# Cross-attention and a quantized feed-forward on one core: a new order of the stages on all engines, other tenants in four PSUM banks, and 72 unread products on TensorE

## The chip, the cores and the metric

The kernel runs on one core of a Trainium2 chip. The metric is the device time of one execution in microseconds (us); less is better. Engines are named as in the profile: PE is TensorE (PEld its weight loads), DVE VectorE, ACT ScalarE, POOL GpSimd, SP SyncE (which here only issues transfers). "ACTq" and the like are the parts of an engine that issue transfers.

## The reference

For each of 32 batches, a 128 x 128 block of x attends to 128 keys with 16 heads of width 8, and a feed-forward with ternary weights follows. Both halves add to x.

```python
def _L0_xattn_ref(memory, query, b, seq_len):
    k_mem, v_mem = jnp.split(memory, 2, axis=2)            # (32, 128, 128) each
    Q = _split_heads(query, 16) * 8 ** (-0.5)
    logits = jnp.einsum('bhqd,bhkd->bhqk', Q, _split_heads(k_mem, 16)) + b
    valid = (jnp.arange(S)[None, :] < seq_len[:, 0:1]).astype(jnp.float32)
    logits = logits + MASK_VALUE * (1.0 - valid)[:, None, None, :]
    weights = jax.nn.softmax(logits, axis=-1)
    return merge_heads(jnp.einsum('bhqk,bhkd->bhqd', weights, _split_heads(v_mem, 16)))

def _L0_ffn_ref(x, w_gate, w_up, w_down):                  # 128 -> 512 -> 128
    # _bitlinear: x rounded to 255 levels by the peak of its row, w to -1, 0, 1 by its mean size
    gate = jax.nn.silu(_bitlinear(x, w_gate))
    up = _bitlinear(x, w_up)
    return _bitlinear(gate * up, w_down)

x = x + _L0_xattn_ref(ctx_2048, _layernorm(x), L0_xattn_b, itok_Bx1_68_817)
x = x + _L0_ffn_ref(_layernorm(x), w_gate, w_up, w_down)
```

## The kernel before

One batch is one tile of 128 rows, and each engine runs a software pipeline by hand: in step s it calls its stages in a fixed order, each for the batch s plus the number beside it in `step`, and semaphores order the engines among each other. For a batch, TensorE transposes q (spread apart by heads, four blocks) and k, multiplies the scores of 16 heads into four PSUM banks, sums the weighted values, turns the sums back, then transposes the quantized row, multiplies gate and up, transposes h and multiplies down. ScalarE copies each transpose out of PSUM and does the exponential of the scores ("probs") and the tanh of the gate; VectorE does both layer norms' statistics, the attention's division and addition, the row peaks, silu, the product h and the last addition; GpSimd normalizes q, rounds and places the values. The scores hold four of the eight PSUM banks, one batch at a time; the other four banks are shared by several stages each, so a stage also waits until the reader of the bank's former tenant is through. All of x and of the context comes in by five pairs of transfers of growing size (2, 2, 4, 8 and 16 batches), the weights by the queue of ScalarE. A second path, run per head under a flag that is computed at the end, is not taken with these inputs.

Of the kernel before, what the change touches and what calls it, by code (L numbers as in the profile page):

```python
# [30 lines left out]
Q_TURN_AFTER_HQ = -9  # L55
HQ_AFTER_Q_TURN = 8
K_TURN_AFTER_GATE = -6
XQ_AFTER_K_TURN = 5
XQ_AFTER_GATE = -1
SUM_AFTER_TURN = -1  # L60
TURN_AFTER_SUM = 0
UP_AFTER_DOWN = -3
DOWN_AFTER_UP = 2
# [58 lines left out]
def attention_feed_forward(nc, x, ctx, seq_len, key_bias, w_gate, w_up, w_down, out):  # L122
# [10 lines left out]
    with ExitStack() as stack:  # L133
# [59 lines left out]
        neg2 = sb("neg2", [128, 2, 1])  # L193
# [74 lines left out]
        stats2_done, mean2_done, neg2_done, vare2_done, rstd2_done = sem("stats2_done"), sem("mean2_done"), sem("neg2_done"), sem("vare2_done"), sem("rstd2_done")  # L268
# [91 lines left out]
        def _(pool):  # L360
# [29 lines left out]

            def rstd1_of(t, k):

                n = 1 if t.shift else 2
                first = t.side(k - 1, 4)
                pool.wait_ge(eps_made, 1)
                pool.wait_ge(mean1_done, t.count(k))
                pool.tensor_tensor(vare1[:, 0:n], mean1[:, first:first + n, 1:2].rearrange("p b o -> p (b o)"),
                                   eps_all[:, t.pair_at(k)], ALU.add).then_inc(vare1_done, n)
                pool.wait_ge(vare1_done, t.count(k))
                pool.tensor_tensor(rstd1[:, first:first + n], vare1[:, 0:n], half_power[:, 0:n], ALU.pow).then_inc(rstd1_done, n)  # L400

            def q_norm(t, k):

                p, p4 = t.side(k), t.side(k, 4)
                pool.wait_ge(neg1_done, t.count(k))
                pool.wait_ge(rstd1_done, t.count(k))
                if t.has(k - 2):
                    pool.wait_ge(q_turned, t.count(k - 2))
                else:
# [3 lines left out]
                                   neg1[:, p4:p4 + 1], rstd1[:, p4:p4 + 1], ALU.add, ALU.mult).then_inc(q_done, 1)  # L413
# [10 lines left out]
            def rstd2_of(t, k):  # L424

                p = t.side(k)
                pool.wait_ge(mean2_done, t.count(k))
                pool.tensor_tensor(vare2[:, p, :], mean2[:, p, 1:2], eps_col[:, :], ALU.add).then_inc(vare2_done, 1)
                pool.wait_ge(vare2_done, t.count(k))
# [40 lines left out]
            run(step, 12)  # L470
# [11 lines left out]
            def batch(t, b):  # L482
                for stage in (rstd1_of, rstd2_of, x_round, h_round):
# [5 lines left out]
        def _(act):  # L489
# [22 lines left out]
            def w_out(j, into):  # L512

                act.wait_ge(minus_made, 1)
                act.wait_ge(w_turned[j], 1)
                act.activation(into, ups[:, :], ACT.Sign, bias=minus_round[:, :]).then_inc(w_ready[j], 1)

            def w_out_gate():
                w_out(GATE, w_gateT[:, :])

            def w_out_up():
                w_out(UP, w_upT[:, :])

            def w_out_down():
                w_out(DOWN, w_downT[:, :, :].rearrange("p c d -> p (c d)"))

            def w_columns_out():

                act.wait_ge(w_columned, 1)
                act.activation(w_columns[:, :], ups[:, 0:D], ACT.Copy).then_inc(w_columns_ready, 1)  # L530
# [9 lines left out]
            def q_out(t, k):  # L540
# [5 lines left out]
                act.activation(qT[:, p, :], turned[:, :], ACT.Copy).then_inc(qT_done, 1)  # L546
# [36 lines left out]
            def hqT_out(t, k):  # L583
# [5 lines left out]
                act.activation(hqT[:, p, :, :].rearrange("p c s -> p (c s)").bitcast(F32), turned[:, 0:256], ACT.Copy).then_inc(hqT_done, 1)  # L589

            w_sum_gate()
            w_sum_up()

            def step(t):
                t.run(k_out, -1)
                t.once(w_columns_out, 7)
                t.once(w_sum_down, 1)
                t.run(hqT_out, -9)
                t.run(xqT_out, -6)
                t.run(weigh, -2)  # L600
                t.run(tanh_of, -6)
                t.run(q_out, 0)
                t.run(sums_of, -3)
                t.once(w_out_gate, 3)
                t.once(w_out_up, 5)
                t.once(w_out_down, 6)

            run(step, 9)
# [30 lines left out]
        def _(pe):  # L639
            def w_total_of():  # L640
# [3 lines left out]
                pe.matmul(ups[:, 0:3], ones[:, :], w_sum[:, :], start=True, stop=True).then_inc(w_total, 1)  # L644

            def w_turn(j):

                pe.wait_ge(w_meaned, 1)
                pe.wait_ge(w_scaled[j], 1)
                for c in range(NC):  # L650
                    last = pe.transpose(ups[:, c * 128:(c + 1) * 128], w_raw[:, j, c * 128:(c + 1) * 128], ident_f[:, :])  # L651
                last.then_inc(w_turned[j], 1)

            def w_turn_gate():
                w_turn(GATE)

            def w_turn_up():
                pe.wait_ge(w_ready[GATE], 1)
                w_turn(UP)

            def w_turn_down():
                pe.wait_ge(w_ready[UP], 1)
                w_turn(DOWN)

            def w_column_sums():

                pe.wait_ge(halves_made, 3)
                pe.wait_ge(w_ready[DOWN], 1)
                for c in range(NC):
                    last = pe.matmul(ups[:, 0:D], ones_h[:, :], w_downT[:, c, :], start=(c == 0), stop=(c == NC - 1))  # L670
# [8 lines left out]
            def q_turn(t, k):  # L679
# [3 lines left out]
                if t.has(k - 1):  # L683
                    pe.wait_ge(qT_done, t.count(k - 1))
                if t.has(k + Q_TURN_AFTER_HQ):
                    pe.wait_ge(hqT_done, t.count(k + Q_TURN_AFTER_HQ))
                for j in range(PLACES):
                    last = pe.transpose(turned[:, 128 * j:128 * (j + 1)], q_apart[:, p, 128 * j:128 * (j + 1)], ident_f[:, :])  # L688
                last.then_inc(q_turned, 1)

            def k_turn(t, k):

                if t.has(k - 1):
                    pe.wait_ge(kT_done, t.count(k - 1))
                else:
                    pe.wait_ge(idents, 1)
                if t.has(k + K_TURN_AFTER_GATE):
                    pe.wait_ge(silu_done, t.count(k + K_TURN_AFTER_GATE))
                arrived(pe, ctx_in, t, k)
                pe.transpose(k_ps, row(ctx_all, t, k)[:, 0:D], ident_f[:, :]).then_inc(k_turned, 1)  # L700

            def score(t, k):

                p = t.side(k)
                pe.wait_ge(kT_done, t.count(k))
                pe.wait_ge(qT_done, t.count(k))
                if t.has(k - 1):
                    pe.wait_ge(weighed, t.count(k - 1))
# [405 lines left out]
```

## Time and profile before

| | before |
|---|---|
| time, median of 3 runs | 190.23 us (188.56 to 190.28) |
| the profiled execution, its span | 189.2 us |
| PE busy | 145.8 us (77%) |
| DVE busy | 145.7 us (77%) |
| ACT busy | 135.5 us (72%) |
| POOL busy | 108.2 us (57%) |
| chain that ended last | PE 69%, ACT 10%, issue 7%, DVE 6%, DMA 4% |
| first scores product / last one starts | 12.79 / 158.78 us |
| one scores product of 8 instructions, at 12.79 and at 101.71 us | 2.09 and 1.14 us |
| bn_stats and bn_aggr of one batch on DVE, by the timeline | 0.28 and 0.17 us |

The page records one execution, whose span is 189.2 us; the times are those of whole runs. "Busy" counts instructions in work, so an engine at 77% of the span can be nearly full in the middle and idle in the fill and the drain. In the timeline each line is an instruction or several merged ones: start, duration, engine, line of the kernel, operation, what it writes and reads, and in square brackets how long the engine had been idle before it and what released it.

### The profile page before, as it was taken

The page shows a single profiled execution, that of the slowest core. Times are in us where ns is not written, and L with a number is a line of the kernel's source. Part 1 is how long each engine was busy: PE and PEld are TensorE (multiplying, and loading weights), DVE is VectorE, ACT ScalarE, POOL GpSimd, SP SyncE. Part 2 cuts the span into 40 slices and gives each one's busy share as a digit, 9 for nine tenths or more (in the row PEclk, how much of TensorE's full clock was granted, in tenths as well). Part 3 has the DMA queues.
Part 4 walks back from the last instruction along what each step waited for, and adds up shares of the span by engine and source line. Part 5 has one row for each costly group of instructions (what it writes and reads, how often), then busy time and mean ns, then how long its engine had stood idle before and what let it go on. Part 6 is the DMA issues. An engine that isn't in the chain of part 4 may idle for free.

```text
span 189.2 us, 6135 instructions
## 1 busy us (share of the span) xinstructions
PE 145.8 (77%) x1878; PEld 92.6 (49%) x1907; DVE 145.7 (77%) x709; ACT 135.5 (72%) x235; POOL 108.2 (57%) x273
## 2 busy tenths in 40 slices
PE   0077987888888888888888888888888888674541
PEld 0043564445555555555555555555555554442231
DVE  2534056588898989899989898988888888999861
ACT  2255778888888888888888888888888887743210
POOL 5255336557676757676767676767675455555120
PEclk9999999999999999999999999999999999999555
DMA  1999950000000000000000000000000000000100
GB/s 40 300 321 325 326 192 2 5 0 3 16 17 14 17 16 17 16 19 16 14 17 14 19 14 17 16 21 14 17 14 17 16 17 17 14 16 17 31 14 28
DMA packets 12944, 9.59 MB, mean 51 GB/s; under 512 B 1008, under 2 KB 12272, under 8 KB 12912
## 3 DMA queue, kind: packets, MB, share of 16 engines
q1 hardware_dynamic: 11424, 8.39, 15.0%
q10 hardware_dynamic: 1488, 0.80, 1.5%
q8 instruction: 16, 0.26, 0.6%
q14 instruction: 16, 0.13, 0.2%
HBM read 7.09 MB, written 2.10 MB: 49 GB/s over the span
## 4 chain that ended last, share of the span: by engine, by line
PE 69%; ACT 10%; issue 7%; DVE 6%; DMA 4%; ACTq 1%; POOL 0%; DVEq 0%; POOLq 0%
PE scores L711 19%; PE outs L728 16%; PE turned L688 8%; PE gates L762 6%; PE turned L787 5%; PE gates L754 5%; ACT xqT L572 4%; DMA w_raw<-in_w_up 4%; PE ups L799 4%; ACT kT L538 4%; PE gates L700 3%; DVE silu_g L973 1%; ACT probs L555 1%; PE ups L800 1%; PE ups L651 1%
## 5 line engine op out<-in xcount | busy, mean ns | idle before, releaser
L555 ACT ACTIVATE probs<-scores,bias_all 128x2048 f32<-128x2048 f32 x32 | 62.8, 1963 | 0.0
L711 PE MATMUL scores<-qT,kT 32*128 32x512 f32 x256 | 38.4, 670 | 1.4 <-ACT probs L555 1.1
L728 PE MATMUL outs<-probs,v_ones 128*32 128x128 f32 x1024 | 34.6, 276 | 0.8 <-issue 0.8
L688 PE MATMUL turned<-ident_f,q_apart 128*128 128x128 f32 x128 | 21.2, 292 | 11.1 <-POOL q_apart L412 9.9
L456 POOL TENSOR_SCALAR hr<-h,h_fac 128x512 f32<-128x512 f32 x32 | 22.2, 692 | 11.5 <-issue 6.5
L438 POOL TENSOR_SCALAR xc<-x_all,neg 128x128 f32<-128x128 f32 x32 | 12.0, 376 | 29.1 <-DVE x_fac L966 27.9
L728 PEld LDWEIGHTS outs<-probs,v_ones 128*32 128x32 f32 x1024 | 26.1, 109 | 4.7 <-issue 2.0
L412 POOL TENSOR_SCALAR q_apart<-x_all,neg,rstd 128x128 f32<-128x128 f32 x32 | 14.3, 447 | 20.5 <-PE turned L688 19.8
L973 DVE SCALAR_TENSOR_TENSOR silu_g<-tanh_g,gates 128x512 f32<-128x512 f32 x32 | 21.9, 686 | 3.7 <-ACT tanh_g L581 1.9
L983 DVE SCALAR_TENSOR_TENSOR h<-ups,prod_s,silu_g 128x512 f32<-128x512 f32 x32 | 23.7, 741 | 0.0
L581 ACT ACTIVATE tanh_g<-gates,gate_s 128x512 f32<-128x512 f32 x32 | 22.1, 689 | 2.1 <-PE gates L762 2.1
L904 DVE RECIPROCAL denom_all<-outs 128x16 f32<-128x16 f32 x32 | 8.3, 258 | 19.2 <-PE outs L743 19.2
L688 PEld LDWEIGHTS turned<-ident_f,q_apart 128*128 128x128 f32 x128 | 17.1, 152 | 11.4 <-POOL q_apart L412 9.9
L538 ACT ACTIVATE kT<-gates 128x128 f32<-128x128 f32 x32 | 8.9, 278 | 18.5 <-PE gates L700 18.3
L989 DVE TENSOR_REDUCE h_peak<-h 128x1 f32<-128x512 f32 x32 | 21.7, 677 | 0.1
L762 PE MATMUL gates<-w_gateT,xqT 128*128 128x512 bf16 x31 | 12.3, 397 | 11.4 <-ACT xqT L572 11.4
L546 ACT ACTIVATE qT<-turned 128x512 f32<-128x512 f32 x32 | 19.4, 606 | 0.5 <-PE turned L688 0.5
L432 POOL TENSOR_TENSOR rstd<-vare,half_power 128x1 f32<-128x1 f32 x32 | 17.4, 543 | 2.5
L787 PEld LDWEIGHTS turned<-ident_h,hr 128*128 128x128 f16 x128 | 7.9, 102 | 19.7 <-issue 19.4
L589 ACT ACTIVATE hqT<-turned 128x256 f32<-128x256 f32 x32 | 12.2, 380 | 6.9 <-PE turned L787 6.8
L572 ACT ACTIVATE xqT<-gates 128x128 bf16<-128x128 f32 x32 | 8.9, 278 | 11.3 <-PE gates L754 11.3
L799 PE MATMUL ups<-w_downT,hqT 128*128 128x128 f16 x128 | 13.2, 229 | 4.8 <-DVE h L983 2.8
(89 smaller groups left out, 293.1 us busy)
## 6 DMA issues: line engine op xcount, KB each, us to landing
ctx_all<-in_ctx SPq DMA_DIRECT2D x1, 2048.0 KB, 15.2
result<-x_all SPq DMA_DIRECT2D x32, 64.0 KB, 1.5
ctx_all<-in_ctx SPq DMA_DIRECT2D x1, 1024.0 KB, 11.7
ctx_all<-in_ctx SPq DMA_DIRECT2D x2, 256.0 KB, 7.0
ctx_all<-in_ctx SPq DMA_DIRECT2D x1, 512.0 KB, 9.5
x_all<-in_x SPq DMA_DIRECT2D x1, 512.0 KB, 9.2
x_all<-in_x SPq DMA_DIRECT2D x2, 128.0 KB, 5.8
w_raw<-in_w_gate ACTq DMA_DIRECT2D x1, 256.0 KB, 6.8
```

Source lines behind the costliest of these rows:

```text
L456: pool.tensor_scalar(hr[:, p, :], h[:, p, :], h_fac[:, p, :], HALF_ROUND, ALU.mult, ALU.add).then_inc(hr_done, 1)
L546: act.activation(qT[:, p, :], turned[:, :], ACT.Copy).then_inc(qT_done, 1)
L555: act.activation(probs[:, p, :, :].rearrange("p h q -> p (h q)"), scores[:, :], ACT.Exp, bias=bias_all[:, t.at(k)], scale=SCALE).then_inc( ...
L581: act.activation(tanh_g[:, p, :], gates[:, :], ACT.Tanh, scale=gate_s[:, p, :]).then_inc(tanh_done, 1)
L688: last = pe.transpose(turned[:, 128 * j:128 * (j + 1)], q_apart[:, p, 128 * j:128 * (j + 1)], ident_f[:, :])
L711: last = pe.matmul(scores[:, 512 * g:512 * (g + 1)], kT[rows, p, :], qT[rows, p, :], start=True, stop=True)
L728: last = pe.matmul(sums_ps[32 * c:32 * (c + 1), 128 * r:128 * (r + 1)], pair[:, 32 * i:32 * (i + 1)], probs[:, p, 2 * (4 * r + c) + i, :], ...
L762: pe.matmul(gates[:, :], xqT[:, p, :], w_gateT[:, :], start=True, stop=True).then_inc(gated, 1)
L799: pe.matmul(down_ps, hqT[:, p, c, :], w_downT[:, c, :], start=(c == 0), stop=False)
L973: dve.scalar_tensor_tensor(silu_g[:, p, :], tanh_g[:, p, :], 1.0, gates[:, :], ALU.add, ALU.mult).then_inc(silu_done, 1)
L983: dve.scalar_tensor_tensor(h[:, p, :], ups[:, :], prod_s[:, p, :], silu_g[:, p, :], ALU.mult, ALU.mult).then_inc(h_done, 1)
L989: dve.tensor_reduce(h_peak[:, p, :], h[:, p, :], AX.X, ALU.max, apply_absolute_value=True).then_inc(h_peaked, 1)
```

## The change

All four engines get another order of their stages and other distances between them in batches. VectorE now takes the first statistics (`stats1_of`, `mean1_of`) 21 batches ahead of the attention's addition, with room for all 32 results. `neg_mean2` is gone; GpSimd forms the negated difference itself, and the sign is undone in `x_factor`. In PSUM, `ups` now also holds q's transposes (before: `turned`), `turned` holds the turned sums, k's transpose and the down product, and `outs` holds the sums and h's transposes; the waits that guard the banks follow from that. The weights' transposes go through `gates` and `outs` in place of `ups`. TensorE multiplies 56 products of 128 columns that nobody reads, ahead of its first transpose, and 8 more in each of its first two steps.

```diff
-        mean1 = sb("mean1", [128, 4, 2])
-        neg1 = sb("neg1", [128, 4])
+        mean1 = sb("mean1", [128, B, 2])
+        neg1 = sb("neg1", [128, B])
         vare1 = sb("vare1", [128, 2])
-        rstd1 = sb("rstd1", [128, 4])
+        rstd1 = sb("rstd1", [128, B])
...
         scores = bank("scores", 2048)
+        outs = bank("outs")
         turned = bank("turned")
-        outs = bank("outs")
         gates = bank("gates")
         ups = bank("ups")
-        turned_h = turned[:, :].bitcast(F16)
+        sums_ps = outs[:, 0:256]
+        hq_ps = outs[:, 256:512]
+        tokens_ps = turned[:, 0:256]
+        k_ps = turned[:, 256:384]
+        down_ps = turned[:, 384:512]
         xq_ps = gates[:, 0:128]
-        k_ps = gates[:, 128:256]
-        sums_ps = outs[:, 0:256]
-        tokens_ps = outs[:, 256:512]
-        down_ps = ups[:, 0:128]
+        q_ps = ups
...
             def xc_of(t, k):
                 p = t.side(k)
-                pool.wait_ge(neg2_done, t.count(k))
-                pool.tensor_scalar(xc[:, p, :], row(x_all, t, k), 1.0, neg2[:, p, :], ALU.mult, ALU.add).then_inc(xc_done, 1)
+                pool.wait_ge(mean2_done, t.count(k))
+                pool.tensor_scalar(xc[:, p, :], row(x_all, t, k), -1.0, mean2[:, p, 0:1], ALU.mult, ALU.add).then_inc(xc_done, 1)
...
             def step(t):
-                t.run(h_round, -12)
                 t.run(q_norm, -2)
-                t.once(w_scale_up, 5)
-                t.run(xc_of, -8)
-                t.run(x_round, -9)
+                t.run(v_beside_ones, -4)
+                t.run(x_round, -7)
+                t.run_pair(vare1_of, 0)
+                t.once(w_scale_gate, 4)
+                t.run(h_round, -9)
+                t.run(vare2_of, -6)
+                t.once(w_scale_down, 5)
+                t.once(w_scale_up, 4)
+                t.run(xc_of, -6)
                 t.run_pair(rstd1_of, 0)
-                t.run(rstd2_of, -8)
-                t.run(v_beside_ones, -6)
-                t.once(w_scale_gate, 6)
-                t.once(w_scale_down, 9)
-            run(step, 12)
+                t.run(rstd2_of, -6)
+            run(step, 9)
...
             def step(t):
-                t.run(k_out, -1)
-                t.once(w_columns_out, 7)
+                t.run(xqT_out, -5)
+                t.run(hqT_out, -7)
                 t.once(w_sum_down, 1)
-                t.run(hqT_out, -9)
-                t.run(xqT_out, -6)
-                t.run(weigh, -2)
-                t.run(tanh_of, -6)
+                t.once(w_sum_up, 1)
+                t.once(w_out_up, 4)
+                t.once(w_out_gate, 3)
                 t.run(q_out, 0)
-                t.run(sums_of, -3)
-                t.once(w_out_gate, 3)
-                t.once(w_out_up, 5)
-                t.once(w_out_down, 6)
-            run(step, 9)
+                t.once(w_columns_out, 6)
+                t.run(tanh_of, -5)
+                t.run(weigh, -1)
+                t.run(sums_of, -2)
+                t.run(k_out, 0)
+                t.once(w_out_down, 3)
+            run(step, 7)
...
             def q_turn(t, k):
                 p = t.side(k)
                 pe.wait_ge(q_done, t.count(k))
-                if t.has(k - 1):
+                if t.has(k - 6):
+                    pe.wait_ge(h_done, t.count(k - 6))
+                elif t.has(k - 1):
                     pe.wait_ge(qT_done, t.count(k - 1))
-                if t.has(k + Q_TURN_AFTER_HQ):
-                    pe.wait_ge(hqT_done, t.count(k + Q_TURN_AFTER_HQ))
-                for j in range(PLACES):
-                    last = pe.transpose(turned[:, 128 * j:128 * (j + 1)], q_apart[:, p, 128 * j:128 * (j + 1)], ident_f[:, :])
-                last.then_inc(q_turned, 1)
-            def k_turn(t, k):
-                if t.has(k - 1):
-                    pe.wait_ge(kT_done, t.count(k - 1))
                 else:
                     pe.wait_ge(idents, 1)
-                if t.has(k + K_TURN_AFTER_GATE):
-                    pe.wait_ge(silu_done, t.count(k + K_TURN_AFTER_GATE))
+                for j in range(PLACES):
+                    last = pe.transpose(q_ps[:, 128 * j:128 * (j + 1)], q_apart[:, p, 128 * j:128 * (j + 1)], ident_f[:, :])
+                last.then_inc(q_turned, 1)
+            def k_turn(t, k):
                 arrived(pe, ctx_in, t, k)
+                if t.has(k - 7):
+                    pe.wait_ge(finished, t.count(k - 7))
+                elif t.has(k - 3):
+                    pe.wait_ge(x1_done, t.count(k - 3))
+                elif t.has(k - 1):
+                    pe.wait_ge(kT_done, t.count(k - 1))
                 pe.transpose(k_ps, row(ctx_all, t, k)[:, 0:D], ident_f[:, :]).then_inc(k_turned, 1)
...
             def sum_keys(t, k):
                 p = t.side(k)
-                if t.has(k - 1):
-                    pe.wait_ge(sums_out, t.count(k - 1))
-                if t.has(k + SUM_AFTER_TURN):
-                    pe.wait_ge(x1_done, t.count(k + SUM_AFTER_TURN))
-                pe.wait_ge(v_set, t.count(k))
                 if not t.shift:
                     pe.wait_ge(weighed, t.count(k))
+                pe.wait_ge(v_set, t.count(k))
+                if t.has(k - 5):
+                    pe.wait_ge(hqT_done, t.count(k - 5))
+                elif t.has(k - 4):
+                    pe.wait_ge(w_columns_ready, 1)
+                elif t.has(k - 3):
+                    pe.wait_ge(sums_out, t.count(k - 1))
+                elif t.has(k - 2):
+                    pe.wait_ge(w_ready[UP], 1)
+                elif t.has(k - 1):
+                    pe.wait_ge(sums_out, t.count(k - 1))
+                else:
+                    pe.wait_ge(w_meaned, 1)
...
             def sums_turn(t, k):
                 p = t.side(k)
-                if t.has(k - 1):
-                    pe.wait_ge(x1_done, t.count(k - 1))
-                if t.has(k + TURN_AFTER_SUM):
-                    pe.wait_ge(sums_out, t.count(k + TURN_AFTER_SUM))
                 pe.wait_ge(sums_out, t.count(k))
+                if t.has(k + 2):
+                    pe.wait_ge(kT_done, t.count(k + 2))
+                elif t.has(k - 5):
+                    pe.wait_ge(finished, t.count(k - 5))
...
             def xq_turn(t, k):
                 p = t.side(k)
                 pe.wait_ge(xr_done, t.count(k))
-                if t.has(k + XQ_AFTER_GATE):
-                    pe.wait_ge(silu_done, t.count(k + XQ_AFTER_GATE))
-                if t.has(k + XQ_AFTER_K_TURN):
-                    pe.wait_ge(kT_done, t.count(k + XQ_AFTER_K_TURN))
+                if t.has(k - 1):
+                    pe.wait_ge(silu_done, t.count(k - 1))
+                else:
+                    pe.wait_ge(w_ready[DOWN], 1)
                 pe.transpose(xq_ps, xr[:, p, :], ident_f[:, :]).then_inc(xq_turned, 1)
...
+            def project_up(t, k):
+                p = t.side(k)
+                if t.has(k + 5):
+                    pe.wait_ge(qT_done, t.count(k + 5))
+                elif t.has(k - 1):
+                    pe.wait_ge(h_done, t.count(k - 1))
                 pe.wait_ge(xqT_done, t.count(k))
-                pe.matmul(gates[:, :], xqT[:, p, :], w_gateT[:, :], start=True, stop=True).then_inc(gated, 1)
-            def project_up(t, k):
-                p = t.side(k)
-                if t.has(k - 1):
-                    pe.wait_ge(h_done, t.count(k - 1))
-                else:
+                if not t.has(k - 1):
                     pe.wait_ge(w_ready[UP], 1)
-                    pe.wait_ge(w_columns_ready, 1)
-                if t.has(k + UP_AFTER_DOWN):
-                    pe.wait_ge(finished, t.count(k + UP_AFTER_DOWN))
-                pe.wait_ge(xqT_done, t.count(k))
                 pe.matmul(ups[:, :], xqT[:, p, :], w_upT[:, :], start=True, stop=True).then_inc(upped, 1)
...
             def hq_turn(t, k):
                 p = t.side(k)
                 pe.wait_ge(hr_done, t.count(k))
-                if t.has(k - 1):
+                if t.has(k + 4):
+                    pe.wait_ge(sums_out, t.count(k + 4))
+                elif t.has(k - 1):
                     pe.wait_ge(hqT_done, t.count(k - 1))
-                if t.has(k + HQ_AFTER_Q_TURN):
-                    pe.wait_ge(qT_done, t.count(k + HQ_AFTER_Q_TURN))
                 low = hr[:, p, :].bitcast(F16).rearrange("p (n two) -> p n two", two=2)[:, :, 0]
+                turned_h = hq_ps.bitcast(F16)
...
             def down(t, k):
                 p = t.side(k)
-                if t.has(k - 1):
+                pe.wait_ge(hqT_done, t.count(k))
+                if t.has(k + 4):
+                    pe.wait_ge(x1_done, t.count(k + 4))
+                elif t.has(k - 1):
                     pe.wait_ge(finished, t.count(k - 1))
-                if t.has(k + DOWN_AFTER_UP):
-                    pe.wait_ge(h_done, t.count(k + DOWN_AFTER_UP))
-                pe.wait_ge(hqT_done, t.count(k))
...
             def step(t):
-                t.once(w_turn_gate, 4)
-                t.once(w_turn_down, 7)
+                t.run(sums_turn, -4)
+                t.run(project_gate, -6)
                 t.run(score, -2)
-                t.run(hq_turn, -9)
+                t.run(project_up, -6)
+                t.once(w_total_of, 2)
+                t.run(down, -8)
+                t.once(w_turn_down, 4)
+                t.run(sum_keys, -3)
+                t.run(xq_turn, -5)
                 t.run(k_turn, -1)
-                t.once(w_column_sums, 7)
-                t.once(w_total_of, 2)
-                t.run(sums_turn, -4)
-                t.once(w_turn_up, 5)
-                t.run(project_up, -7)
-                t.run(xq_turn, -6)
-                t.run(project_gate, -6)
                 t.run(q_turn, 0)
-                t.run(down, -9)
-                t.run(sum_keys, -3)
-            run(step, 9)
+                t.once(between_first, 0)
+                t.once(between_first, 1)
+                t.once(w_turn_gate, 2)
+                t.once(w_turn_up, 4)
+                t.once(w_column_sums, 6)
+                t.run(hq_turn, -7)
+            def unread_products(n):
+                for _ in range(n):
+                    pe.matmul(scores[:, 0:128], ones_h[:, :], ident_h[:, :], start=True, stop=True)
+            def between_first():
+                unread_products(8)
+            pe.wait_ge(halves_made, 3)
+            unread_products(56)
+            run(step, 8)
...
-                if t.has(k - 4):
-                    dve.wait_ge(q_done, t.count(k - 4))
-                dve.bn_aggr(mean1[:, t.side(k, 4), :], stats1[:, t.side(k), :]).then_inc(mean1_done, 1)
+                dve.bn_aggr(mean1[:, t.side(k, B), :], stats1[:, t.side(k), :]).then_inc(mean1_done, 1)
...
                 dve.wait_ge(stats2_done, t.count(k))
+                if t.has(k - 2):
+                    dve.wait_ge(xc_done, t.count(k - 2))
                 dve.bn_aggr(mean2[:, p, :], stats2[:, p, :]).then_inc(mean2_done, 1)
-            def neg_mean2(t, k):
-                p = t.side(k)
-                dve.wait_ge(mean2_done, t.count(k))
-                if t.has(k - 2):
-                    dve.wait_ge(xc_done, t.count(k - 2))
-                dve.tensor_scalar(neg2[:, p, :], mean2[:, p, 0:1], -1.0, None, ALU.mult).then_inc(neg2_done, 1)
...
+            def out_scale(t, k):
+                p = t.side(k)
+                dve.wait_ge(h_amped, t.count(k))
                 dve.tensor_tensor(out_s[:, p, :], h_amp[:, p, :], w_mean[:, 2:3], ALU.mult).then_inc(out_s_done, 1)
...
             def step(t):
-                t.once(range_of, 43)
-                t.run(x_peak_of, -10)
+                t.run(silu_of, -24)
+                t.run(finish, -26)
+                t.run(mean2_of, -22)
+                t.run(h_product, -24)
+                t.once(w_scales, 4)
                 t.run(stats1_of, 0)
-                t.run(denom_of, -9)
-                t.run(h_factor, -13)
                 t.run(mean1_of, 0)
-                t.run(attn_of, -9)
-                t.run(h_product, -12)
-                t.run(x1_of, -9)
-                t.run(x_amp_of, -10)
-                t.run(h_peak_of, -12)
-                t.run(stats2_of, -9)
-                t.run(finish, -14)
-                t.run(mean2_of, -9)
-                t.once(w_scales, 5)
-                t.run(x_inv_of, -10)
+                t.run(x_peak_of, -22)
+                t.run(h_peak_of, -24)
+                t.run(prod_scale, -23)
+                t.run(x_amp_of, -22)
+                t.run(denom_of, -21)
+                t.run(h_amp_of, -24)
                 t.run_pair(neg_mean1, 0)
-                t.run(h_amp_of, -12)
-                t.run(neg_mean2, -9)
-                t.run(x_factor, -10)
-                t.run(silu_of, -11)
-            run(step, 14)
+                t.run(x_inv_of, -22)
+                t.run(attn_of, -21)
+                t.run(gate_scale, -22)
+                t.run(out_scale, -25)
+                t.run(x1_of, -21)
+                t.run(x_factor, -22)
+                t.run(h_factor, -24)
+                t.run(stats2_of, -21)
+                t.once(range_of, 55)
+            run(step, 26)
```

## Rows read from the trace of the kernel before

**Rows 1.** Timeline, the fill and one step: start us, us, engine, line, work [idle before].

```profile
24.77 0.29 DVE L916 TENSOR_TENSOR x_all<-x_all,outs 128x128 f32<-128x128 f32 x1
...
101.71 1.14 PE L711 MATMUL scores<-qT,kT 32*128 32x512 f32 x8
...
103.76 0.30 PE L754 MATMUL gates<-ident_f,xr 128*128 128x128 f32 x1 [0.24 <-ACT kT L538]
...
104.43 0.39 PE L762 MATMUL gates<-w_gateT,xqT 128*128 128x512 bf16 x1 [0.37 <-ACT xqT L572]
...
106.48 1.14 PE L711 MATMUL scores<-qT,kT 32*128 32x512 f32 x8
```

**Rows 2.** Windows: stretch and its length, busy us of each engine, clock, DMA.

```profile
100.00:150.00 50.00, 43.91 (x630) 29.03 (x638) 43.92 (x220) 42.65 (x73) 32.48 (x81) 1.00 0.06 16
```

**Rows 3.** The chain of waits that ended last, its end: start us, us, what.

```profile
158.78 1.14 PE scores L711 x8
...
184.55 0.59 PE ups L799 x4
```

More of the change, by code:

```diff
@@ L53 @@
 GATE, UP, DOWN = 0, 1, 2
[L55 to L63, printed above, removed]
 class Turn:
@@ L389, in w_scale_down, with vare1_of @@
                 w_scale(DOWN)
+            def vare1_of(t, k):
+                n = 1 if t.shift else 2
+                first = t.side(k - 1, B)
+                pool.wait_ge(mean1_done, t.count(k))
+                pool.wait_ge(eps_made, 1)
+                pool.tensor_tensor(vare1[:, 0:n], mean1[:, first:first + n, 1:2].rearrange("p b o -> p (b o)"),
+                                   eps_all[:, t.pair_at(k)], ALU.add).then_inc(vare1_done, n)
             def rstd1_of(t, k):
                 n = 1 if t.shift else 2
[L394 to L398, printed above, removed]
+                first = t.side(k - 1, B)
                 pool.wait_ge(vare1_done, t.count(k))
@@ L402, in q_norm @@
             def q_norm(t, k):
-                p, p4 = t.side(k), t.side(k, 4)
+                p, b = t.side(k), t.side(k, B)
+                pool.wait_ge(rstd1_done, t.count(k))
                 pool.wait_ge(neg1_done, t.count(k))
-                pool.wait_ge(rstd1_done, t.count(k))
                 if t.has(k - 2):
@@ L482, in batch @@
             def batch(t, b):
-                for stage in (rstd1_of, rstd2_of, x_round, h_round):
+                for stage in (vare1_of, rstd1_of, vare2_of, rstd2_of, x_round, h_round):
                     t.run(stage, 0)
@@ L545, in q_out @@
                     act.wait_ge(scored, t.count(k - 2))
-                act.activation(qT[:, p, :], turned[:, :], ACT.Copy).then_inc(qT_done, 1)
+                act.activation(qT[:, p, :], q_ps[:, :], ACT.Copy).then_inc(qT_done, 1)
             def weigh(t, k):
@@ L643, in w_total_of, with w_turn, w_turn_down @@
                 pe.wait_ge(w_summed, 3)
-                pe.matmul(ups[:, 0:3], ones[:, :], w_sum[:, :], start=True, stop=True).then_inc(w_total, 1)
-            def w_turn(j):
-                pe.wait_ge(w_meaned, 1)
+                pe.matmul(outs[:, 0:3], ones[:, :], w_sum[:, :], start=True, stop=True).then_inc(w_total, 1)
+            def w_turn(j, bank):
                 pe.wait_ge(w_scaled[j], 1)
                 for c in range(NC):
-                    last = pe.transpose(ups[:, c * 128:(c + 1) * 128], w_raw[:, j, c * 128:(c + 1) * 128], ident_f[:, :])
+                    last = pe.transpose(bank[:, c * 128:(c + 1) * 128], w_raw[:, j, c * 128:(c + 1) * 128], ident_f[:, :])
                 last.then_inc(w_turned[j], 1)
             def w_turn_gate():
-                w_turn(GATE)
+                w_turn(GATE, gates)
             def w_turn_up():
+                pe.wait_ge(sums_out, 2)
+                w_turn(UP, outs)
+            def w_turn_down():
                 pe.wait_ge(w_ready[GATE], 1)
[L659 to L663, printed above, removed]
+                w_turn(DOWN, gates)
             def w_column_sums():
+                pe.wait_ge(sums_out, 4)
+                pe.wait_ge(w_ready[DOWN], 1)
                 pe.wait_ge(halves_made, 3)
-                pe.wait_ge(w_ready[DOWN], 1)
                 for c in range(NC):
-                    last = pe.matmul(ups[:, 0:D], ones_h[:, :], w_downT[:, c, :], start=(c == 0), stop=(c == NC - 1))
+                    last = pe.matmul(outs[:, 0:D], ones_h[:, :], w_downT[:, c, :], start=(c == 0), stop=(c == NC - 1))
                 last.then_inc(w_columned, 1)
@@ L887, in mean1_of @@
                 dve.wait_ge(stats1_done, t.count(k))
-                if t.has(k - 4):
-                    dve.wait_ge(q_done, t.count(k - 4))
-                dve.bn_aggr(mean1[:, t.side(k, 4), :], stats1[:, t.side(k), :]).then_inc(mean1_done, 1)
+                dve.bn_aggr(mean1[:, t.side(k, B), :], stats1[:, t.side(k), :]).then_inc(mean1_done, 1)
             def neg_mean1(t, k):
-                first = t.side(k - 1, 4)
+                first = t.side(k - 1, B)
                 dve.wait_ge(mean1_done, t.count(k))
-                if t.has(k - 4):
-                    dve.wait_ge(q_done, t.count(k - 4))
                 dve.tensor_scalar(neg1[:, first:first + 2], mean1[:, first:first + 2, 0:1].rearrange("p b o -> p (b o)"),
@@ L955, in x_inv_of, with gate_scale @@
                 p = t.side(k)
+                dve.wait_ge(x_amped, t.count(k))
+                dve.reciprocal(x_inv[:, p, :], x_amp[:, p, :]).then_inc(x_inved, 1)
+            def gate_scale(t, k):
+                p = t.side(k)
+                dve.wait_ge(x_amped, t.count(k))
                 if not t.has(k - 1):
                     dve.wait_ge(w_consts, 2)
-                dve.wait_ge(x_amped, t.count(k))
-                dve.reciprocal(x_inv[:, p, :], x_amp[:, p, :]).then_inc(x_inved, 1)
                 dve.tensor_tensor(gate_s[:, p, :], x_amp[:, p, :], gate_c[:, :], ALU.mult).then_inc(scales_done, 1)
@@ L965, in x_factor, with prod_scale @@
                 dve.wait_ge(x_inved, t.count(k))
-                dve.scalar_tensor_tensor(x_fac[:, p, :], x_inv[:, p, :], QMAX, rstd2[:, p, :], ALU.mult, ALU.mult).then_inc(x_faced, 1)
+                dve.scalar_tensor_tensor(x_fac[:, p, :], x_inv[:, p, :], -QMAX, rstd2[:, p, :], ALU.mult, ALU.mult).then_inc(x_faced, 1)
+            def prod_scale(t, k):
+                p = t.side(k)
+                dve.wait_ge(x_amped, t.count(k))
                 dve.scalar_tensor_tensor(prod_s[:, p, :], x_amp[:, p, :], prod_c[:, :], x_amp[:, p, :], ALU.mult, ALU.mult).then_inc(prods_done, 1)
@@ L1001, in h_factor @@
                 dve.reciprocal(h_fac[:, p, :], h_amp[:, p, :]).then_inc(h_faced, 1)
+            def out_scale(t, k):
+                p = t.side(k)
+                dve.wait_ge(h_amped, t.count(k))
                 dve.tensor_tensor(out_s[:, p, :], h_amp[:, p, :], w_mean[:, 2:3], ALU.mult).then_inc(out_s_done, 1)
@@ L1088, in batch @@
                 heads_of(dve, b, head)
-                for stage in (denom_of, attn_of, x1_of, stats2_of, mean2_of, xc_whole, x_peak_of, x_amp_of, x_inv_of,
-                              x_factor, silu_of, h_product, h_peak_of, h_amp_of, h_factor, finish):
+                for stage in (denom_of, attn_of, x1_of, stats2_of, mean2_of, xc_whole, x_peak_of, x_amp_of, x_inv_of, gate_scale,
+                              x_factor, prod_scale, silu_of, h_product, h_peak_of, h_amp_of, h_factor, out_scale, finish):
                     t.run(stage, 0)
```

45 lines of the change are left out of this document (23 added, 22 removed).

## The prediction

> Between its fill and its drain the kernel repeats a step of 4.77 us: the score product of one batch starts at 101.71, that of the next at 106.48 [rows 1]. TensorE is busy 43.9 of 50 us there, VectorE 43.9, ScalarE 42.7 [rows 2], about 4.2, 4.2 and 4.1 us per step, so no engine fills the step. What stretches it is one round trip: the first transpose of the quantized rows at 103.76 is followed by its gate product at 104.43 only [rows 1], and about 0.4 us of that is a plain wait of TensorE on ScalarE's copy, with another 0.24 us ahead of the transpose.
>
> In the new order the transposes of k, q and h and the turned sums stand between that transpose and the gate product, over a microsecond of work, so I expect this wait to vanish. VectorE loses the negated mean, and its first statistics run 21 batches ahead and are gone for the last third. The next limits lie close: TensorE's own work, and a loop of the exponential (1.96), the copy of the sums behind it (0.4), which the transposes of h now wait for, then those, the turned sums, the gate and the next scores (1.9 together), near 4.4 us. I take 4.4 us.
>
> The fill should not shorten. The 72 products may let the first scores run sooner, but the fourth transpose of k now waits for the first attention addition, which stood at 24.77 [rows 1] and now comes behind 21 statistics whose last rows land near 22 us (an estimate from the queue's rates): about 25 again, the fourth score at 26.5. Then 28 steps of 4.4 reach the last score at 149.7 instead of 158.78 [rows 3]. From there to the last down product there were seven steps in 25.8 us [rows 3], now six: 22.1, and 4.6 to the end. Sum 176.4, as a run about 177.
>
> The strongest way to the other side: q's transposes now wait for the product of the same step; if VectorE reaches it late, behind finish, steps of 5.0 us end the kernel near 194.
>
> I predict 177 us, 169 to 186; faster 0.84, same 0.06, slower 0.10.

## The result and the profile after

| | before | after |
|---|---|---|
| time, median | 189.64 us (4 runs) | 179.82 us (4 runs, 179.78 to 179.99) |
| ratio to before, 95% interval | | 0.950 (0.9455 to 0.9549) |
| span of the profiled execution | 189.2 us | 178.2 us (its time 179.99) |
| fourth scores product starts | 26.20 us | 28.97 us |
| last scores product starts | 158.78 us | 153.20 us |
| last down product starts | 184.55 us | 173.58 us |

The change is 5.0% faster. The starts split the 11.0 us of span: the fill costs 2.8 us more up to the fourth scores product, the 28 steps from the fourth to the last take 124.2 us in place of 132.6 (8.4 less), and from there to the last down product 20.4 in place of 25.8 (5.4 less). In the two profiled executions the inputs did not land alike: the first statistics on VectorE start at 5.65 us after and at 6.91 before, so the fill as the kernel makes it costs some 4 us more, not 2.8 (an estimate: 2.8 + 1.3).

From the page of the kernel after: the span, each engine's busy time, the clock granted to TensorE in 40 slices, and the chain that ended last.

```profile
span 178.2 us, 6184 instructions
PE 150.4 (84%) x1949; PEld 94.4 (53%) x1979; DVE 151.7 (85%) x677; ACT 135.5 (76%) x235; POOL 107.1 (60%) x273
PEclk9999995899999999999999999999999999999955
PE 66%; DVE 13%; issue 11%; POOL 4%; DMA 2%; ACT 1%; DVEq 0%; POOLq 0%; ACTq 0%
```

The timeline of the kernel after, in the order of [rows 1]: the weights' mean, the last of the first statistics ahead of the first attention addition, that addition, the fourth scores product, an early wait, one step, and the last wait ahead of the last scores product.

```profile
13.06 0.16 DVE L870 TENSOR_SCALAR w_mean<-outs 128x3 f32<-128x3 f32 x1 [4.35 <-PE outs L622]
...
24.94 0.29 DVE L882 BATCH_NORM_STATS2 stats<-x_all 128x6 f32<-128x128 f32 x1
...
26.03 0.29 DVE L912 TENSOR_TENSOR x_all<-x_all,turned 128x128 f32<-128x128 f32 x1
26.46 0.45 PE L680 MATMUL turned<-ident_f,ctx_all 128*128 128x128 f32 x1 [4.50 <-DVE x_all L912]
28.97 2.09 PE L691 MATMUL scores<-qT,kT 32*128 32x512 f32 x8
...
37.84 0.40 PE L648 MATMUL outs<-w_downT,ones_h 128*128 128x128 f16 x4 [0.21 <-ACT sums_sb L542]
...
100.41 1.14 PE L691 MATMUL scores<-qT,kT 32*128 32x512 f32 x8
...
103.09 0.33 PE L742 MATMUL gates<-ident_f,xr 128*128 128x128 f32 x1
...
103.54 0.37 ACT L542 ACTIVATE sums_sb<-outs 128x256 f32<-128x256 f32 x1
...
103.95 0.29 ACT L550 ACTIVATE xqT<-gates 128x128 bf16<-128x128 f32 x1
104.02 0.24 PEld L775 LDWEIGHTS outs<-ident_h,hr 128*128 128x128 f16 x4 [0.23 <-issue]
104.05 0.38 PE L775 MATMUL outs<-ident_h,hr 128*128 128x128 f16 x4
...
104.27 0.39 PE L731 MATMUL turned<-ident_f,sums_sb 128*128 128x128 f32 x2
...
104.39 0.10 PEld L750 LDWEIGHTS gates<-w_gateT,xqT 128*128 128x128 bf16 x1
104.81 1.14 PE L691 MATMUL scores<-qT,kT 32*128 32x512 f32 x8
...
152.44 0.38 PE L775 MATMUL outs<-ident_h,hr 128*128 128x128 f16 x4 [0.52 <-ACT sums_sb L542]
```

The step is 4.40 us (100.41 to 104.81). The transpose of the quantized rows at 103.09 and the gate product (its matmul's record is missing here; its weights load at 104.39 stands for it) are now 1.3 us apart, with the transposes of k, q, h and the sums between, and the wait of TensorE on ScalarE's copy is gone. In the fill there is a new wait, 4.50 us ahead of 26.46, and behind it the scores product takes 2.09 us again.

Windows of the kernel after, with the row that answers to [rows 2] first; then the gap in the fill and what follows it, single steps, and the drain. Columns: stretch and length, busy us of PE, PEld, DVE, ACT, POOL (instructions), granted clock, DMA share, GB/s.

```profile
100.00:150.00 50.00, 48.08 (x650) 29.07 (x661) 47.40 (x211) 45.76 (x80) 34.48 (x88) 1.00 0.06 17
...
21.00:26.40 5.40, 0.97 (x32) 0.70 (x30) 4.24 (x22) 1.73 (x2) 0.00 (x0) 0.95 0.86 273
26.40:31.00 4.60, 4.54 (x21) 2.74 (x21) 3.04 (x16) 2.03 (x4) 2.53 (x9) 0.50 0.02 4
...
34.29:38.66 4.37, 4.01 (x54) 2.33 (x55) 4.05 (x18) 3.84 (x8) 2.11 (x6) 1.00 0.01 2
51.85:56.25 4.40, 4.25 (x58) 2.60 (x59) 4.30 (x22) 4.03 (x9) 3.11 (x9) 1.00 0.05 15
100.41:104.81 4.40, 4.24 (x59) 2.59 (x60) 4.07 (x18) 4.03 (x9) 3.29 (x8) 1.00 0.07 19
153.20:173.58 20.38, 11.97 (x141) 7.18 (x144) 19.68 (x82) 9.20 (x19) 8.74 (x19) 0.89 0.06 18
```

The same two kinds of stretch before the change, a step and the drain:

```profile
101.71:106.48 4.77, 4.16 (x63) 2.74 (x60) 4.30 (x24) 4.04 (x8) 2.81 (x7) 1.00 0.06 17
158.78:184.55 25.77, 15.89 (x159) 9.21 (x162) 22.40 (x96) 10.82 (x23) 11.38 (x26) 0.81 0.07 20
```

By the records, TensorE's idle time in a step went from 4.77 - 4.16 = 0.61 us to 4.40 - 4.24 = 0.16. Both numbers are too high, since the records of one product are mostly missing in each kernel: of the up product before (28 of 32 batches) and of the gate product after (30 of 32). The weights of the up product are loaded right ahead of the 0.24 us that stand idle before the transpose at 103.76:

```profile
103.25 0.10 PEld L775 LDWEIGHTS ups<-w_upT,xqT 128*128 128x128 bf16 x1
```

So a part of those 0.24 us is work. The 0.37 us ahead of the gate product are a wait in full. VectorE's busy time is 4.30 us in the step at 51.85, where first statistics still run beside it, and 4.07 at 100.41, where they have ended, and both steps take 4.40.

The end of the chain of waits after, as in [rows 3]:

```profile
153.20 1.18 PE scores L691 x8
...
173.58 0.59 PE turned L787 x4
```

### The profile page after: what moved, and what is told of

Read it like the earlier page. It is cut to its first block, busy times and chain, and to the rows that moved or that the text cites. A ratio compares the mean times of both kernels' runs of the same rounds, so it can differ in the third digit from the quotient of the medians.

```text
span 178.2 us, 6184 instructions
## 1 busy us (share of the span) xinstructions
PE 150.4 (84%) x1949; PEld 94.4 (53%) x1979; DVE 151.7 (85%) x677; ACT 135.5 (76%) x235; POOL 107.1 (60%) x273
## 4 chain that ended last, share of the span: by engine, by line
PE 66%; DVE 13%; issue 11%; POOL 4%; DMA 2%; ACT 1%; DVEq 0%; POOLq 0%; ACTq 0%
PE scores L691 20%; PE outs L716 14%; PE ups L668 8%; PE outs L775 6%; PE ups L762 4%; PE turned L731 4%; PE gates L742 3%; PE turned L787 3%; DVE stats L882 3%; DMA seq_i<-in_seq_len 2%; PE turned L680 2%; DVE mean L888 1%; DVE h L983 1%; DVE h_peak L989 1%; ACT sums_sb L542 1%
## 5 line engine op out<-in xcount | busy, mean ns | idle before, releaser
L423 POOL TENSOR_SCALAR xr<-xc,x_fac 128x128 f32<-128x128 f32 x32 | 11.8, 370 | 39.9 <-DVE h_fac L1001 19.6
L559 ACT ACTIVATE tanh_g<-gates,gate_s 128x512 f32<-128x512 f32 x32 | 22.1, 691 | 0.3
L668 PE MATMUL ups<-ident_f,q_apart 128*128 128x128 f32 x128 | 20.4, 283 | 0.5 <-DVE h L983 0.2
L567 ACT ACTIVATE hqT<-outs 128x256 f32<-128x256 f32 x32 | 12.3, 384 | 11.1 <-PE outs L775 11.1
L524 ACT ACTIVATE qT<-ups 128x512 f32<-128x512 f32 x32 | 19.0, 594 | 2.0 <-PE ups L668 2.0
L775 PE MATMUL outs<-ident_h,hr 128*128 128x128 f16 x128 | 12.7, 223 | 4.1 <-POOL hr L432 2.1
L668 PEld LDWEIGHTS ups<-ident_f,q_apart 128*128 128x128 f32 x128 | 14.0, 143 | 3.5 <-issue 1.1
L691 PEld LDWEIGHTS scores<-qT,kT 32*128 32x128 f32 x256 | 10.2, 186 | 9.8 <-issue 9.4
L787 PE MATMUL turned<-w_downT,hqT 128*128 128x128 f16 x128 | 12.8, 224 | 2.8 <-DVE x_all L912 1.5
L400 POOL TENSOR_TENSOR vare<-mean,eps_col 128x1 f32<-128x1 f32 x32 | 6.1, 192 | 13.7 <-DVE mean L928 12.2
L787 PEld LDWEIGHTS turned<-w_downT,hqT 128*128 128x128 f16 x128 | 9.7, 100 | 7.7 <-ACT hqT L567 3.3
```

The source lines that it names most:

```text
L524: act.activation(qT[:, p, :], q_ps[:, :], ACT.Copy).then_inc(qT_done, 1)
L559: act.activation(tanh_g[:, p, :], gates[:, :], ACT.Tanh, scale=gate_s[:, p, :]).then_inc(tanh_done, 1)
L668: last = pe.transpose(q_ps[:, 128 * j:128 * (j + 1)], q_apart[:, p, 128 * j:128 * (j + 1)], ident_f[:, :])
L691: last = pe.matmul(scores[:, 512 * g:512 * (g + 1)], kT[rows, p, :], qT[rows, p, :], start=True, stop=True)
L775: last = pe.transpose(turned_h[:, c * 128:(c + 1) * 128], low[:, c * 128:(c + 1) * 128], ident_h[:, :])
L787: pe.matmul(down_ps, hqT[:, p, c, :], w_downT[:, c, :], start=(c == 0), stop=False)
```

## The experiments

The first four ran on one chip in one series, where the kernel before took 191.38 us (median); the fifth ran beside a kernel before of 191.09 us. Ratios are to the kernel before of the same series. "Step" is the mean of the 28 steps from the fourth to the last scores product.

| | time, us | ratio (95%) | span | 4th scores product | step | last scores to last down product |
|---|---|---|---|---|---|---|
| before | 189.64 | 1 | 189.2 | 26.20 | 4.73 | 25.8 |
| the change | 179.82 | 0.950 (0.946 to 0.955) | 178.2 | 28.97 | 4.44 | 20.4 |
| row transpose back at the gate | 200.14 | 1.053 (1.042 to 1.063) | 198.2 | 29.68 | 5.07 | 21.9 |
| statistics 9 ahead | 174.43 | 0.916 (0.909 to 0.923) | 172.4 | 24.11 | 4.40 | 20.4 |
| gap filled | 178.80 | 0.938 (0.931 to 0.946) | 177.2 | 28.52 | 4.40 | 20.7 |
| without the 72 products | 181.39 | 0.953 (0.945 to 0.962) | 178.5 | 29.89 | 4.40 | 20.7 |
| before, with the 72 products | 189.47 | 0.995 (0.991 to 0.999) | 187.7 | 24.21 | 4.73 | 26.3 |

### The row transpose back at the gate product

```diff
             def step(t):
                 t.run(sums_turn, -4)
+                t.run(xq_turn, -6)
                 t.run(project_gate, -6)
...
-                t.run(xq_turn, -5)
```

> The changed kernel with one stage moved back: the transpose of the quantized rows stands directly ahead of the gate product of the same batch, so that TensorE waits for ScalarE's copy between the two as it did before the change. Theory (hiding this round trip is what shortened the step): the step grows from 4.40 by about 0.6 us to 4.9 to 5.0, and the kernel takes about 194 us. Rival (VectorE's relief shortened the step): it stays at 4.4 to 4.5 us, and the kernel takes 180 to 182.

Measured: 200.14 us, slower than before the change. From the timeline of one step, TensorE and its weight loads:

```profile
99.61 0.39 PE L731 MATMUL turned<-ident_f,sums_sb 128*128 128x128 f32 x2
...
99.83 0.27 PE L742 MATMUL gates<-ident_f,xr 128*128 128x128 f32 x1
...
100.47 0.10 PEld L750 LDWEIGHTS gates<-w_gateT,xqT 128*128 128x128 bf16 x1 [0.60 <-ACT xqT L550]
...
100.80 1.14 PE L691 MATMUL scores<-qT,kT 32*128 32x512 f32 x8 [0.69 <-ACT xqT L550]
```

The wait that came with it, from the list of waits of the same kernel (waiter, releaser: us in total, times, longest):

```profile
PE scores L691 <- ACT xqT L550: 19.3, 28, 0.7
```

The idle stretch is put down to the scores product because the gate product's record is missing. The wait itself is shorter than 0.69 us: the transpose ends at 100.10 and the gate's weights load at 100.47, which is 0.37 us as before the change; the gate product fills the rest. The stretch is there in 28 steps, and the step is 5.05 us in the steady part, 5.07 in the mean. From the turned sums to the scores TensorE takes 1.19 us (99.61 to 100.80) in place of 0.54 (104.27 to 104.81), and these 0.65 us are what the step grew by. VectorE's relief was left in place and did not help, so the rival falls. The run does not undo the change exactly: the step gets longer than the 4.77 us before, because here the transpose and the wait stand between the turned sums and the next scores. The expectation was 6 us short: it put 0.5 to 0.6 us on each step, and the step grew by 0.63 to 0.67, the drain by 1.5 more. The kernel before with this one transpose moved was not run.

### The statistics 9 batches ahead, as before

```diff
-                t.run(silu_of, -24)
-                t.run(finish, -26)
-                t.run(mean2_of, -22)
-                t.run(h_product, -24)
+                t.run(silu_of, -12)
+                t.run(finish, -14)
+                t.run(mean2_of, -10)
+                t.run(h_product, -12)
                 t.once(w_scales, 4)
                 t.run(stats1_of, 0)
...
-                t.run(denom_of, -21)
+                t.run(denom_of, -9)
...
-                t.once(range_of, 55)
-            run(step, 26)
+                t.once(range_of, 43)
+            run(step, 14)
```

All other stages of VectorE behind the attention move by the same 12.

> The changed kernel with VectorE's stages at their old distance: the statistics run 9 batches ahead of the attention addition in place of 21; the order within a step is kept. Theory (the order around TensorE's step makes the gain, and the 21 batches only cost time in the fill): the step stays at 4.40 us, the first attention addition comes near 20 us in place of 26.0, TensorE does not stand still for 4.5 us and its clock does not fall, the fourth scores product starts near 24 in place of 29.0, and the kernel takes about 174.5 us. Rival (VectorE's relief in the steady part makes the gain): the step grows to 4.6 to 4.7 us as long as statistics run beside it, some 11 steps more, which gives back 2.5 to 3.5 us: 177 to 178, and more if the step reaches 4.77.

Measured: 174.43 us, 5.4 us under the change itself; the intervals of the two ratios do not touch. Timeline:

```profile
20.49 0.29 DVE L912 TENSOR_TENSOR x_all<-x_all,turned 128x128 f32<-128x128 f32 x1
...
24.11 1.14 PE L691 MATMUL scores<-qT,kT 32*128 32x512 f32 x8
```

A window of it in which the first statistics run beside every step (columns as above):

```profile
50.00:100.00 50.00, 48.20 (x651) 29.00 (x661) 48.85 (x239) 45.69 (x80) 35.67 (x91) 1.00 0.06 17
```

The attention addition comes 5.5 us earlier than in the change, although the first statistics started 1.2 us later here (6.81 against 5.65); counted from the weights' mean it comes 6.90 us behind it (13.59 to 20.49) in place of 12.97 (13.06 to 26.03). No gap follows, the clock stays at 1.00 up to the drain, and the step is 4.40 us with the statistics beside it (VectorE busy 48.85 of 50 us). The 21 batches gave the steady part nothing and took 5 to 6 us in the fill.

### The gap filled with unread products

```diff
                 t.run(xq_turn, -5)
+                t.once(in_the_gap, 4)
                 t.run(k_turn, -1)
...
+            def in_the_gap():
+                pe.wait_ge(qT_done, 4)
+                for _ in range(72):
+                    pe.matmul(q_ps[:, 0:128], ones_h[:, :], ident_h[:, :], start=True, stop=True)
```

> The changed kernel with 72 more unread products in the gap of 4.5 us in which TensorE waits for the first attention addition (into the bank of q's transposes, behind the fourth copy of q and ahead of the fourth transpose of k). Theory: the gap stays, but the clock does not fall behind it; the transposes before the fourth scores product (1.2 us less) and the step from the fourth to the fifth (5.25 to 4.4) come back: about 177.8 us in place of 179.8. Rival: what follows the gap waits for VectorE anyway, and the time stays at 179.8 +- 0.4.

Measured: 178.80 us. TensorE's timeline:

```profile
22.62 4.19 PE L818 MATMUL ups<-ident_h,ones_h 128*128 128x128 f16 x72
27.19 0.30 PE L680 MATMUL turned<-ident_f,ctx_all 128*128 128x128 f32 x1 [0.37 <-DVE x_all L918]
...
28.52 1.14 PE L691 MATMUL scores<-qT,kT 32*128 32x512 f32 x8
...
32.89 1.14 PE L691 MATMUL scores<-qT,kT 32*128 32x512 f32 x8
```

The attention addition came at 26.75 here, 0.72 us later than in the change's own trace, since the inputs landed later in this series. Counted from it, the fifth scores product starts 6.1 us later in place of 8.3 (26.03 to 34.29): the fall of the clock cost 2.1 us, as expected. The times agree less sharply: the ratio is 0.938 in place of 0.950, and the two intervals just touch.

### Without the 72 products

```diff
-                t.once(between_first, 0)
-                t.once(between_first, 1)
...
-            pe.wait_ge(halves_made, 3)
-            unread_products(56)
             run(step, 8)
```

> The changed kernel without its 72 unread products. Theory: they do shorten the early part, for the first scores product then runs slow again (2.09 us as before, in place of 1.14), the sum of the weights' sizes and with it the whole queue of statistics on VectorE starts about 1.5 us later, and the first attention addition moves from 26.0 to about 27.5: 181.3 us in place of 179.8. Rival: the fill is set by the arrival of the last rows of x, and the products are worth nothing: 179.8 +- 0.3, with the first attention addition still at 26.0.

Measured: 181.39 us, but the runs spread from 180.27 to 182.03, the series is not that of the change, and the intervals of the two ratios overlap: by the times this is inconclusive. Timeline:

```profile
28.12 0.29 DVE L900 TENSOR_TENSOR x_all<-x_all,turned 128x128 f32<-128x128 f32 x1
...
28.55 0.30 PE L680 MATMUL turned<-ident_f,ctx_all 128*128 128x128 f32 x1 [3.29 <-DVE x_all L900]
...
29.89 1.14 PE L691 MATMUL scores<-qT,kT 32*128 32x512 f32 x8
34.26 1.14 PE L691 MATMUL scores<-qT,kT 32*128 32x512 f32 x8
```

The attention addition comes 1.4 us later than in the run with the gap filled (26.75, same series), near the 1.5 expected. But the gap is shorter, 3.29 us, and the scores product behind it takes 1.14 us, so that the fifth scores product starts at 34.26, where the change has it at 34.29, although VectorE's first statistics started 1.1 us later here (6.74 against 5.65), with the inputs. In the change as made, the products' gain is lost again in the gap.

### The kernel before with the 72 products alone

```diff
                 t.run(q_turn, 0)
+                t.once(between_first, 0)
+                t.once(between_first, 1)
...
+            pe.wait_ge(halves_made, 3)
+            unread_products(56)
             run(step, 9)
```

> The kernel before, with only the 72 unread products added, at the same places (56 ahead of the first transposes of q, 8 behind those of the first and of the second batch). Theory: there the products are worth about 2 us, for the first two scores products and the transposes around them (4.1 us of TensorE at 2.09 us each) run at the fast rate from the start, no 4.5 us gap follows in which the clock could fall again, and the step of 4.77 us stays: ratio to before 0.987, some 2 us of span. Rival: the landing of the inputs and weights sets the fill, and the ratio is 1.00 +- 0.003.

Measured: ratio 0.995 (0.991 to 0.999), 189.47 us; the span is 187.7. Timeline:

```profile
13.06 1.14 PE L711 MATMUL scores<-qT,kT 32*128 32x512 f32 x8
...
27.93 1.14 PE L711 MATMUL scores<-qT,kT 32*128 32x512 f32 x8
```

The fifth scores product starts 2.0 us earlier than before the change (27.93 against 29.92), as expected, and so does the last one (156.78 against 158.78); the drain is 0.5 us longer, and about 1 us (0.5%) is seen in the times. By the times the expected 0.987 lies outside the interval, and the rival's 1.00 +- 0.003 just overlaps it: the worth lies between the two. The products alone explain about a tenth of the 5%.

## Why the prediction was right, and where it was off

The kernel went from 189.64 to 179.82 us; 177 was predicted, with 169 to 186 as the range. The direction and the mechanism of the steady part held; two terms of the sum were off in opposite directions and in part made up for each other, so that the total is nearer than its parts.

**The step, predicted 4.4 us, measured 4.40: right, and this is the main cause.** Before the change TensorE transposed the quantized rows, waited 0.37 us for ScalarE's copy of them, and only then multiplied the gate, in every step of 4.77 us. In the new order the transposes of k, q and h and of the sums lie between, and the wait is gone. That the gain hangs on this was shown by putting that one transpose back ahead of its gate product and leaving all else of the change: TensorE again waited 0.37 us between the two, the step was 5.07 us in the mean, and the kernel took 200.14 us. The reverse, this one move in the kernel before, was not run, so it is not shown that it gives the whole gain without the rest of the new order. The prediction also counted 0.24 us ahead of that transpose as lost time; a part of it is the up product, most of whose records are missing from the trace. From the fourth to the last scores product the change saves 8.4 of the 11.0 us of span.

**The next limit, put at a loop of the exponential, the copy of the sums, h's transposes, the turned sums, the gate and the next scores: borne out by the traces.** The terms as predicted add up to 4.26 us and were taken as 4.4. In the steps from 43 to 149 us of the changed kernel h's transposes start 0.14 to 0.15 us behind the end of that copy and 3.64 to 3.65 us behind the scores, in all but one, while q's transposes start 0.46 to 0.65 us ahead of them: it is the copy that sets them. Where TensorE has less to do, the step is no shorter. From 34.29 to 38.66 us h's transposes don't run yet; the column sums in their place wait 0.21 us for the copy, and the step is 4.37. From 148.80 to 153.20 us no q is left to transpose; h's transposes wait 0.52 us for the copy, and the step is 4.40. With the row transpose put back at the gate product this loop got longer by 0.65 us, and the step with it. TensorE has little to spare in a full step: it is busy 4.24 of 4.40 us without the gate product's matmuls, most of whose records are missing. The wait in this loop guards a bank, not data: h's transposes go to other columns of the bank from which the sums are copied. The Trainium skill asks for this in "PSUM — Partial Sum Buffer", section "PSUM bank collisions raise a hardware error": guard PSUM "by bank × quadrant (by bank is the simple version), not by address". No run here lets the two engines meet in a bank, and none gives the two stages a bank each, so what the guard costs is open.

**VectorE's relief in the steady part, named beside the order as a second ground: wrong.** VectorE was 43.9 of 50 us busy, so less work seemed to help. But steps with the first statistics beside them (VectorE busy 4.30 us) and steps without (4.07) both take 4.40, and with the statistics put back to 9 batches ahead the step was 4.40 throughout. An engine that is nearly full and still not the last to arrive gives nothing back when it is relieved. The other half of the relief, the negated mean, was not put back; it took 0.14 us of VectorE before, which on top of 4.07 would still be under 4.40 (an estimate).

**The fill, predicted to put the fourth scores product at 26.5 us: it came at 28.97, and this is the term that failed.** The order of the cause was right: that product's k must wait for the first attention addition, which stands behind the statistics that run ahead on VectorE (22 batches by the trace). Two sizes were wrong, and the inputs, which landed 1.3 us earlier than in the trace of the kernel before, hid a part of it. The addition came at 26.03, not about 25: the statistics were taken to end when the last rows of x land, near 22 us, but they start only when the weights' mean is known (13.06 us) and then run 12 us on end, 18 batches at about 0.66 us. The addition comes 12.97 us behind that mean here, and 12.96 and 12.97 in two runs where the mean came at 13.79 and 15.15 us, so it is this queue and not the landing that sets it. And what follows the addition was taken at the fast clock. TensorE stood still for 4.50 us, the granted clock was 0.50 of full speed from 26.4 to 31.0, which is 1.2 of 2.4 GHz, and the scores product took 2.09 in place of 1.14 us; so the fifth product came 5.3 us behind the fourth, not 4.4. With the gap filled by 72 more unread products the scores product behind it took 1.14 us, and 2.1 us came back. The Trainium skill describes this loss in "TensorE: Matmul & The Clock Gate", section "HAM oscillation — how this bites in real kernels": after a wait of TensorE, there for a transfer, the next work starts cold. The trace agrees here, for a wait on VectorE, with 0.50 behind the 4.50 us; behind a wait of 3.29 us, in the run without the 72 products, the next scores product took 1.14 us.

With VectorE's stages put back to 9 batches ahead and all else left, the addition came at 20.49, there was no gap, and the kernel took 174.43 us, a ratio of 0.916 (0.909 to 0.923) to the kernel before, against 0.950 (0.946 to 0.955) for the change. The change carries this loss of 5 to 6 us in itself; its gain would otherwise have been 8%.

**The drain, predicted 22.1 us from the last scores to the last down product: 20.4.** The order of the stages makes it six steps in place of seven, as said. Each was taken at the old 25.77 / 7 = 3.68 us; they took 20.38 / 6 = 3.40. VectorE is busy 19.68 of those 20.38 us (97%), against 22.40 of 25.77 (87%) before, which points to VectorE as what sets the pace there; no run tested it. Which of its changes, the order or the lost negated mean, made its steps shorter was not tried either.

**The 72 unread products, taken as worth nothing in the sum: borne out by the trace of this change, within the noise of the times.** Added alone to the kernel before, they bring the fifth scores product forward by 2.0 us and the time by a ratio of 0.995 (0.991 to 0.999). In the changed kernel the attention addition comes about 1.4 us earlier with them, but TensorE's gap is 4.50 us in place of 3.29 and the clock is at 0.50 behind it, so the fifth scores product starts at 34.29 us with them and at 34.26 without (where, besides, the first statistics started 1.1 us later). The ratio to the kernel before is 0.953 (0.945 to 0.962) without them and 0.950 (0.946 to 0.955) with them.

**The way to the slower side, steps of 5.0 us because q's transposes wait for the product of the same step: it came in one step of the 28, and was small.** In the step from 78.25 us q's transposes waited 0.23 us for h, and the step took 4.57 us. Otherwise h ends just in time: at 103 us it ends at 103.27, and q's transposes start at 103.41, right behind k's, and still ahead of the copy of the sums for which the next stage waits.

The errors add up: the last scores product was expected at 149.7 and came at 153.20 (3.5 late, 2.5 of it in the fill and 0.9 in the step behind it), the drain was 1.7 shorter, and the time of the run is 1.8 us above its span where 0.6 was allowed. The late fill and the short drain made up for each other in part, by luck.

## What to carry to other kernels

In a pipeline ordered by hand, look for a short product of an engine whose result goes through another engine and comes straight back; put independent work between the two halves before taking work off an engine that is merely busy. When stages run further ahead on an in-order engine, count what then stands ahead of the first result that others wait for: here 12 batches more cost 5 to 6 us in the fill, and the wait of 4.50 us that this gave TensorE also cost its clock. Price each part in the stage where its wait ends last: here the order paid in the steady part, the distance was paid for in the fill, and the sum hid both.

## What the runs showed of the hardware that was not expected

The granted clock in the records does not show the slow start. In the kernel before it reads 1.00 from 10 to 15 us (the third number from the end):

```profile
10.00:15.00 5.00, 4.43 (x18) 2.23 (x19) 1.15 (x5) 2.60 (x7) 2.02 (x5) 1.00 1.11 322
```

The first scores product falls into this stretch and took 2.09 us, as one did at a granted 0.50 in the changed kernel; with 56 unread products ahead it took 1.14. The duration of a known product tells the clock there, the column does not.

Unread products raised the clock (the first scores product took 1.14 us behind 56 of them, 2.09 without) and held it (4.19 us of them in the gap, and 1.14 us behind it in place of 2.09). But by speeding up the first part they lengthened the wait behind it: with them the wait was 4.50 us and the clock fell to 0.50, without them it was 3.29 us and the scores product after it took 1.14 us.
